# Grouped attention scores on one Trainium2 core: split keys and queries, values one step later, division moved to the output projection

**Profile.** How to read it: one execution, slowest core, us unless ns; L and a number is a source line. 1 busy time by engine, 2 the same in 40 slices (tenths; PEclk the granted TensorE clock), 3 DMA queues, 4 the chain that set the end, 5 groups by cost and what they waited for, 6 DMA issues and landing times.

```text
span 1649.4 us, 31248 instructions
## 1 busy us (share of the span) xinstructions
PE 1541.9 (93%) x8710; PEld 1245.6 (76%) x8711; DVE 1141.7 (69%) x2485; ACT 754.5 (46%) x2298; POOL 410.1 (25%) x441
## 2 busy tenths in 40 slices
PE   4999999986999999979999999999999998989998
PEld 3566666655777777768888888888888887878886
DVE  2667767776488888877777777777777777443353
ACT  2235656651465556544444444444444444323331
POOL 3012222217166666631111111111111111100000
PEclk9999999997999999989999999999999999999999
DMA  5414666337434355537787878787878785434421
GB/s 197 153 58 165 215 237 216 102 115 224 165 97 128 102 172 172 169 113 234 226 281 229 284 231 286 235 283 231 289 243 290 233 290 195 148 116 129 140 70 52
DMA packets 208858, 309.71 MB, mean 188 GB/s; under 512 B 19827, under 2 KB 159635, under 8 KB 204004
## 3 DMA queue, kind: packets, MB, share of 16 engines
q1 hardware_dynamic: 173284, 193.00, 36.6%
q0 software_dynamic: 24528, 84.78, 16.0%
q10 hardware_dynamic: 10928, 30.54, 4.7%
HBM read 249.79 MB, written 58.46 MB: 187 GB/s over the span
## 4 chain that ended last, share of the span: by engine, by line
PE 51%; DMA 2%; issue 1%; SPq 1%; DVE 1%; ACT 0%; POOL 0%; ACTq 0%; DVEq 0%
PE ps L1074 13%; PE ps L1056 7%; PE ps L1065 6%; PE ps L1057 6%; PE ps L1110 4%; PE ps L1112 4%; PE ps L1111 4%; PE ps L1076 3%; DMA cache<-in_k_pages 2%; PE ps L1066 2%; SPq L383 1%; PE ps L1182 0%; PE ps L1169 0%; PE ps L1170 0%; PE ps L1144 0%
## 5 line engine op out<-in xcount | busy, mean ns | idle before, releaser
L768 ACT ACTIVATE p_all<-p_all,negmax 128x544 f32<-128x544 f32 x256 | 191.7, 749 | 343.8 <-DVE negmax L1514 343.7
L1074 PEld LDWEIGHTS ps<-stage,cache 128*128 128x128 f32 x2048 | 248.5, 191 | 63.4 <-DVE stage L1531 24.0
L1074 PE MATMUL ps<-stage,cache 128*128 128x128 f32 x2048 | 275.5, 277 | 16.4 <-issue 12.7
L579 POOL DMA_INDIRECT cache<-in_v_pages,value_rows x120 | 112.6, 938 | 546.8 <-PE ps L1076 469.3
L1514 DVE CUSTOM_DVE_ANT_0 p_all<-ps,mask_all 128x544 f32<-128x544 f32 x256 | 185.0, 723 | 24.8 <-PE ps L1057 7.2
L1056 PE MATMUL ps<-cache,q_all 128*128 128x288 f32 x512 | 168.0, 410 | 3.3 <-DMA cache<-in_k_pages 2.6
L1001 PE MATMUL ps<-w_hi,x_hi 128*128 128x512 f32 x384 | 159.0, 414 | 6.2 <-DVE x_lo L1441 5.2
L1367 DVE TENSOR_TENSOR w_lo<-cache,w_hi 128x1024 fp32r<-128x1024 f32 x94 | 114.7, 1221 | 59.3 <-ACT w_hi L629 57.5
L1065 PE MATMUL ps<-ident,p_all 128*128 128x128 f32 x1024 | 153.7, 273 | 2.1 <-DVE p_all L1522 2.1
L1057 PE MATMUL ps<-cache,q_all 128*128 128x256 f32 x512 | 153.2, 381 | 0.0
L1003 PE MATMUL ps<-w_hi,x_lo 128*128 128x512 f32 x384 | 151.5, 395 | 0.0
(11 more groups left out here) (231 smaller groups left out, 3116.1 us busy)
## 6 DMA issues: line engine op xcount, KB each, us to landing
cache<-in_k_pages SPq DMA_DIRECT2D x512, 128.0 KB
cache<-in_experts SPq DMA_DIRECT2D x16, 1536.0 KB, 7.2
rope_dram<-stage SPq DMA_DIRECT2D x80, 256.0 KB, 2.5
q_all<-rope_dram SPq DMA_DIRECT2D x32, 512.0 KB
arena<-o_dram SPq DMA_DIRECT2D x30, 448.0 KB, 3.9
routed_dram<-arena ACTq DMA_DIRECT2D x47, 256.0 KB, 2.0
wstage<-in_wqkv SPq DMA_DIRECT2D x11, 1024.0 KB, 5.4
o_dram<-acc ACTq DMA_DIRECT2D x4, 2048.0 KB, 12.1
```

The costliest lines, as they stand in the source:

```text
L768: nc.scalar.activation(p_sb[n % RING][:, :], p_sb[n % RING][:, :], ACT.Exp, bias=negmax[:, n % RING:n % RING + 1], scale=-1.0, accum_out=r ...
L1074: mm(bank(6)[:, 0:P], v_sb[slot][:, c, hk * D:(hk + 1) * D], pt_sb[n % 2][:, c * P:(c + 1) * P], start=c == 0, stop=False)
```

**Timings so far.**

- time, median of 3 runs: 1650.51 us (1650.05 to 1650.97)
- the profiled execution: time, span: 1651.09 us, 1649.4 us
- TensorE matmul busy: 1541.9 us (93%)
- TensorE weight load busy: 1245.6 us (76%)
- VectorE busy: 1141.7 us (69%)
- ScalarE busy: 754.5 us (46%)
- GpSimd busy: 410.1 us (25%)
- mean DMA rate: 188 GB/s
- mean granted TensorE clock: 0.983

**Reference program.**

```python
def _L1_cond_ref(x, Wq, Wk, Wv, Wo, q_norm_w, k_norm_w, k_cache, v_cache, block_table, cache_seqlens):
    q, k, v = ...            # projections, rmsnorm and rope of q and k
    k_all = jnp.concatenate([k_cache[block_table].reshape(bsz, L, HK, D), k], axis=1)
    v_all = jnp.concatenate([v_cache[block_table].reshape(bsz, L, HK, D), v], axis=1)
    valid_c = jnp.arange(L)[None, :] < cache_seqlens[:, None]
    scores = jnp.einsum('bqhd,bkhd->bhqk', q, k_all) * SCALE      # after repeating k_all, v_all
    scores = jnp.where(valid[:, None, None, :], scores, -1e+30)
    probs = jax.nn.softmax(scores, axis=-1)
    o = jnp.einsum('bhqk,bkhd->bqhd', probs, v_all).reshape(bsz, seqlen, HQ * D)
    return jnp.einsum('bse,de->bsd', o, Wo)
```

**Change tried.**

- Keys and queries are each split into a rounded part (`fp32r`, a ScalarE copy) and a rest (a subtraction, of keys on VectorE, of queries on GpSimd), which takes the place of the loaded keys or queries. The scores are three `fp32r` products in place of one float32 product. Keys are split four steps (ScalarE) and three steps (VectorE) ahead.
- The values of step i are computed in step i + 1, behind the scores of step i + 3.
- The masks are made by GpSimd.
- VectorE no longer takes the reciprocal of each step's sums nor scales the probabilities. The sums of 32 steps are transposed at once, inverted, stored to DRAM, and the outputs are multiplied by them in the projection: heads are loaded with a broadcast copy of their inverses (one more load of 448 KB a head), and the last group's inverses come in four broadcast loads.
- Outputs of a group are stored in eight DMAs of 256 KB; the loads for the last layer are spread between those of heads.
- In the projection the second head's first groups are taken before the last group of the first head.

```diff
+        key_hi = [part(f"key_hi{i}", 10752 + i * LK, [P, LK]) for i in range(RING)]
+        query_hi = [part(f"query_hi{s}", 10752 + RING * LK + s * NQ_BLK * P, [P, NQ_BLK, P]) for s in range(2)]
...
-        rowsum = sb("rowsum", [P, RING])
+        rowsum = sb("rowsum", [P, 2 * STEPS])
...
+        def load_scale(queue, h, s):
+
+            of = (inverse_dram[h:h + 1, 0:G - 1, :] if isinstance(h, int) else inverse_dram[bass.ds(h, 1), 0:G - 1, :])
+            queue.dma_start(scale_raw[s], of.rearrange("o g t -> o (g t)").to_broadcast([P, (G - 1) * P])).then_inc(head_in[s], DMA)
 
...
+                load_scale(sp, h, s)
 
             for h in range(2, 4):
                 load_head(h, h % 2)
+            sp.wait_ge(inverse_stored, (G + 1) * (BG * DMA))
+            for quarter in range(4):
+                heads_of = slice(quarter * HQ // 4, (quarter + 1) * HQ // 4)
+                sp.dma_start(last_scale[:, heads_of, :].rearrange("p h t -> p (h t)"),
+                             last_dram[heads_of, :].rearrange("(o h) t -> o (h t)", o=1).to_broadcast([P, HQ // 4 * P]))                    .then_inc(last_in, DMA)
             sp.wait_ge(pv_done, G * STEPS)
             sp.wait_ge(x1_stored, DMA)
-            sp.dma_start(la_sb[:, :, LE * LR:AR], w_router).then_inc(lora_in, DMA)
...
+            def query_low(b, slot):
+
+                for half in range(2):
+                    pool.wait_ge(query_hi_done, b * 2 + (half + 1))
+                    part_of = slice(half * NQ_BLK // 2, (half + 1) * NQ_BLK // 2)
+                    nc.gpsimd.tensor_tensor(query_lo[:, slot, part_of, :], q_sb[slot][:, part_of, :], query_hi[slot][:, part_of, :],
+                                            ALU.subtract).then_inc(query_lo_done, 1)
+
             v_rows = v_pages.rearrange("g t n -> (g t) n")
             pool.wait_ge(value_rows_ready, 1)
+            def make_mask(b, slot):
+
+                if b >= 2:
+                    pool.wait_ge(masked_max, (b - 1) * HK)
+                nc.gpsimd.tensor_scalar(mask[slot][:, :], keyidx[:, :], seq_f[:, b:b + 1], MASKED, ALU.is_ge, ALU.mult)\
+                    .then_inc(mask_ready, 1)
+
+            pool.wait_ge(consts_in, N_CONST * DMA)
+            pool.wait_ge(sq_done, ROPE_BLK * G * REP)
+            query_low(0, 0)
+            make_mask(0, 0)
+            make_mask(1, 1)
+            query_low(1, 1)
             for b in range(2, NB):
                 gather_values(b, b % 2)
+                make_mask(b, b % 2)
+                query_low(b, b % 2)
 
...
             rope_out(ROPE_BLK * G - 1, 1, ROPE_BLK * G // 2 - 1)
 
 
-            def exponential(i, n):
+            def exponential(i, n, parity):
                 act.wait_ge(masked_max, i + 1)
 
                 nc.scalar.activation(p_sb[n % RING][:, :], p_sb[n % RING][:, :], ACT.Exp, bias=negmax[:, n % RING:n % RING + 1],
-                                     scale=-1.0, accum_out=rowsum[:, n % RING:n % RING + 1]).then_inc(exp_done, 1)
...
+            def query_high(slot, half, landed=None):
+                if landed is not None:
+                    act.wait_ge(q_in[slot], landed)
+                part_of = slice(half * NQ_BLK // 2, (half + 1) * NQ_BLK // 2)
+                nc.scalar.activation(query_hi[slot][:, part_of, :], q_sb[slot][:, part_of, :], ACT.Copy).then_inc(query_hi_done, 1)
+
+            def key_high(m, n, landed=None, first=False):
+
+                slot, hk = n // HK % 2, n % HK
+                if landed is not None:
+                    act.wait_ge(kq_in[slot], landed)
+                if not first:
+                    act.wait_ge(scores_done, m - (RING - 1))
+                nc.scalar.activation(key_hi[n % RING][:, :].rearrange("p (c k) -> p c k", k=PSIZE),
+                                     k_sb[slot][:, :, hk * PSIZE:(hk + 1) * PSIZE], ACT.Copy).then_inc(key_hi_done, 1)
+
+            def split_ahead(i):
+
+                b, hk = divmod(i + RING, HK)
+                if b < NB:
+                    if hk < 2:
+                        query_high(b % 2, hk, (b // 2 + 1) * DMA if hk == 0 else None)
+                    key_high(i + RING, (i + RING) % (2 * HK), (b // 2 + 1) * K_DMA if hk == 0 else None)
+
+            def store_heads(g, s, part_of):
 
                 act.wait_ge(ot_ready, g * STEPS + STEPS)
-                to = o_dram[g] if isinstance(g, int) else o_dram[bass.ds(g, 1)].rearrange("o d h t -> (o d) h t")
-                act.dma_start(to, ot_buf[s]).then_inc(o_stored[s], DMA)
+                heads_of = slice(part_of * REP, (part_of + 1) * REP)
+                act.dma_start(o_dram[g, :, heads_of, :], ot_buf[s][:, heads_of, :]).then_inc(o_stored[s], DMA)
+
+            def store_inverse(g):
+
+                act.wait_ge(inverse_ready, g + 1)
+                for n in range(BG):
+                    to = inverse_dram[:, g, n * S:(n + 1) * S] if g < G - 1 else last_dram[:, n * S:(n + 1) * S]
+                    act.dma_start(to.rearrange("(k r) t -> k r t", r=REP),
+                                  inverse_t[n * HK:(n + 1) * HK, :].rearrange("k (r t) -> k r t", r=REP)).then_inc(inverse_stored, DMA)
 
             def first_heads(h):
                 for s in range(2):
-                    act.wait_ge(o_stored[s], 4 * DMA)
+                    act.wait_ge(o_stored[s], 4 * HK * DMA)
+                act.wait_ge(inverse_stored, G * (BG * DMA))
                 act.dma_start(o_raw[h].rearrange("p (g t) -> p g t", g=G - 1),
                               o_dram[0:G - 1, :, h, :].rearrange("g d t -> d g t")).then_inc(head_in[h], DMA)
                 act.dma_start(wo_raw[h], wo[:, h, :]).then_inc(head_in[h], DMA)
-
-            def head_split(h, s, landed, free=None):
-                act.wait_ge(head_in[s], landed)
+                load_scale(act, h, h)
+
+            def head_split(h, s, free=None):
+                act.wait_ge(head_scaled, h + 1)
                 if free is not None:
                     act.wait_ge(head_done, free)
                 nc.scalar.activation(wo_hi[s][:, :], wo_raw[s], ACT.Copy)
@@ -799,44 +888,59 @@
 
...
-                st, keys = ps[n % 2], k_sb[slot][:, :, hk * PSIZE:(hk + 1) * PSIZE]
-                mm(st[:, FIRST:512], q_sb[slot][:, hk, :], keys[:, 0:NPP // 2 + 1], start=True, stop=True)
-                last = mm(st[:, 512:FIRST + LK], q_sb[slot][:, hk, :], keys[:, NPP // 2 + 1:], start=True, stop=True)
+                st, half = ps[n % 2], NPP // 2 + 1
+                k_hi, k_lo = key_hi[n % RING], key_lo[:, slot, :, hk * PSIZE:(hk + 1) * PSIZE]
+                q_hi, q_lo = query_hi[slot][:, hk, :], query_lo[:, slot, hk, :]
+                for to, high, low in ((st[:, FIRST:512], k_hi[:, 0:half * PSIZE], k_lo[:, 0:half]),
+                                      (st[:, 512:FIRST + LK], k_hi[:, half * PSIZE:LK], k_lo[:, half:])):
+                    mm(to, q_hi, high, start=True, stop=False)
+                    mm(to, q_lo, high, start=False, stop=False)
+                    last = mm(to, q_hi, low, start=False, stop=True)
                 last.then_inc(scores_done, 1)
 
             def p_transpose(i, n):
-                pe.wait_ge(p_ready, i + 1)
+                pe.wait_ge(exp_done, i + 1)
+                if i >= 1:
+                    pe.wait_ge(pt_dve, i)
+                    pe.wait_ge(pt_act, i)
                 p = p_sb[n % RING]
                 for c in range(LC):
                     dst = bank(4 + c // 2)[:, c % 2 * P:(c % 2 + 1) * P]
                     transpose(dst, p[:, c * P:(c + 1) * P], ident[:, :])
                 transpose(bank(5)[0:S, 2 * P:3 * P], p[:, L:LK], ident[:, :]).then_inc(pt_done, 1)
 
-            def values(i, n, slot, hk, first=False):
+            def values(i):
+                (b, hk), n, slot = divmod(i, HK), i % 2, i // HK % 2
+                if hk == 0:
+                    pe.wait_ge(v_in[slot], b // 2 * DMA + V_FIRST)
+                    if b >= 2:
+                        pe.wait_ge(gathered_in[slot], b // 2 * (LC * DMA))
                 pe.wait_ge(pt_dve, i + 1)
                 pe.wait_ge(pt_act, i + 1)
-                if not first:
+                if i >= 1:
                     pe.wait_ge(ot_ready, i)
                 for c in range(LC):
                     mm(bank(6)[:, 0:P], v_sb[slot][:, c, hk * D:(hk + 1) * D], pt_sb[n % 2][:, c * P:(c + 1) * P],
@@ -1076,33 +1193,37 @@
                 mm(bank(6)[:, 0:P], vn_sb[slot][:, hk * D:(hk + 1) * D], ptn_sb[n % 2][:, :], start=False, stop=True)\
                     .then_inc(pv_done, 1)
 
-            KQ_DMA, V_FIRST = (NPP + 2) * DMA, (NPP + 1) * DMA
-
...
+
+            def sums_transpose(parity):
+
+                transpose(bank(7)[0:STEPS, 0:P], rowsum[:, parity * STEPS:(parity + 1) * STEPS], ident[:, :]).then_inc(sums_turned, 1)
+
+            def attention_step(i):
+                p_transpose(i, i)
+                if i % STEPS == 0 and i:
+                    sums_transpose(1 - i // STEPS % 2)
```

(195 more changed lines are left out.)

30 lines of the change are left out of this document (20 added, 10 removed).

**Predicted.** TensorE was taken to bound the attention. Savings of 44 us (score products) and 10 us (mask), less 15 us for waits (10), splits (3) and inverses (2), gave 39 us saved: 1611 us, range 1590 to 1638 us.

**Outcome.** New time over old: 0.9704, so faster.

The kernel after takes 1601.18 us (median of 4 runs, 1596.78 to 1603.44), the kernel before beside it 1650.28 us (1648.30 to 1650.97): a ratio of 0.9704, with a 95% interval of 0.9688 to 0.9720. That is 49.1 us saved.

The account below looks back on a forecast made before the run.

Parts of the forecast that it names:

- the main cause: Attention: TensorE bounds it, busy 323.94 of 330 us, so cheaper score products save 0.17 us a step, 44 us over 256 steps.
- the term of the product: Attention scores: three rounded products over 544 columns take 0.75 us in place of 0.92 us, 44 us saved over 256 steps.
- The irregular steps: Attention: part of the 0.09 us between 2.58 and 2.67 us a step goes with VectorE's mask, say 10 us saved.
- The fuller engines: Attention: ScalarE and VectorE come to 2.2 to 2.3 us of a 2.41 us step, sometimes holding TensorE up; 10 us charged.
- The strongest way to the slow side: Attention: VectorE or ScalarE sets a step of 2.75 us, time about 1671 us; slower was given 0.05.
- The start: Ahead of the attention's first scores: the splits cost 3 us.
- The projection: Projection: the wait for the last group's inverses costs about 2 us; TensorE still ends last.

**Why the prediction was right, and where its steps missed.**

The forecast was 1611 us (1590 to 1638) with a gain from a cheaper score product; 1601.18 us was measured, 49 us saved and not 39. The direction, the range and the main cause held. The sum came as near as it did partly by luck: two of its terms were mis-sized with opposite signs, and the term of the product came out by another way than it was worked out.

By the medians of runs that add the parts of the change one after the other, starting from the kernel before: masks made by GpSimd save 9.5 us (1649.82 to 1640.32), values one step later 18.8 (to 1621.53), splits and moved division with the product still float32 cost 14.3 (to 1635.84), and the rounded product saves 34.7 (to 1601.18). The kernels before that ran beside these took 1648.22 to 1650.28 us, so a difference of 2 us or less between two of them says nothing.

**The main cause: right, its working only in part.** The forecast said that TensorE ends last in the attention and that three rounded products over 544 columns (0.75 us) in place of one float32 product (0.92 us) save 0.17 us of each of 256 steps, 44 us. The median step went from 2.585 to 2.415 us, which is 0.17 us. With the float32 product alone put back in the kernel after, the step was 2.58 us again and the time 1635.84 us: the product is worth 34.7 us by the medians, 40.3 us in the attention of the traces. It is the largest single part of the 49 us. But the six rounded products took 0.84 us and not 0.75. The rest of the 0.17 us was ahead of them: the first rounded product starts 0.03 us behind the start of the step's last transpose, the float32 one 0.11 us, in the kernel before and in the kernel after with it put back. The forecast did not have this, and that its two misses cancel is luck; why the gap is shorter, no run shows. The Trainium skill, "FP8 and Floating Point Precision", section "TensorE Precision Notes", says that true float32 takes four passes through the array. The trace agrees: at the projection's rate of 0.226 us for a rounded product of 512 columns, four passes over 544 columns would take 0.96 us, an estimate, and the float32 product took 0.92. Three would take 0.72 us, so the six shorter products cost 0.12 us over that rate.

**The irregular steps: the mechanism half right, the size too small.** The forecast gave 10 us for the mask that VectorE no longer makes and took 10 us off for waits on the fuller ScalarE, VectorE and GpSimd, so nothing in sum. Measured: what all steps together exceed the median step by fell from 30 to 8 us, 22 us in sum. The step that failed is leaving out the values taken one step later. In the kernel before, a late mask delayed maximum, exponential, ScalarE's copy and the values of the same step. With only the masks moved to GpSimd the kernel before took 1640.32 us in place of 1649.82; with the values one step later as well, 1621.53 us, and the steps exceeded the median by 1.8 us. With the later values in place the mask matters less: putting it back on VectorE in the kernel after cost 4.3 us.

**The fuller engines: feared too much.** The forecast put ScalarE and VectorE at 2.2 to 2.3 us of a step. Between 1000 and 1330 us they were busy for 260.74 and 279.21 of 330 us, which is 1.91 and 2.04 us of a step of 2.415, and held TensorE for almost nothing: it was busy 328.06 us. The strongest way to the slow side, a step of 2.75 us set by VectorE or ScalarE, did not come about. The price of the splits and of the division moved, within the attention, is 4.8 us (667.3 us with the float32 product and all else of the change, 662.5 us with only masks and values moved), and two single steps of 5.9 and 4.2 us make up all of it. The division had to move for this: the scaling (0.52 us a step) and the reciprocal (0.15) on top of VectorE's 2.04 us would make 2.7 us, more than the step. That is an estimate from the two traces; no run has the rounded product with the scaling left on VectorE.

**The start: right.** Splitting before the first scores was put at 3 us; from the last transpose of rope to the last of the first step's probabilities it went from 7.7 to 10.6 us.

**The projection: the size too small.** The wait for the last group's inverses was put at 2 us. The stage went from 191.4 to 201.4 us. TensorE waited 4.9 us for the last group's first product, as the inverses go to DRAM (issued at 1357.05 us), back in four broadcasts (issued at 1360.96, in use at 1369.04), and through scaling and split; the matmuls behind the wait ran at intervals of 0.43 us in place of 0.23, at a granted clock of 0.50 between 1370 and 1373 us, which is 1.2 GHz. Wait and slow matmuls together are 6.7 us. The four stores and loads had to be costed as a chain of two DMA trips with 2 MB in the second. With the loads issued ahead of that store (on other numbers) the wait went, the stage took 195.6 us and the time was 1593.43 us. The other part of the 10 us is the wait behind GpSimd's addition of the bias, which stands in both kernels: with the slow matmuls behind it 6.3 us before and 9.5 us after, 3.2 us more. The change leaves that addition alone; it falls on another point of VectorE's work.

**Before the attention** the profiled execution after was 3.9 us ahead (719.8 and 723.7 us), in stages that the change leaves alone. The traces of the six other variants of the two kernels reach the same point at 718.3 to 721.6 us, so it is the trace before that is late, by what differs from one execution to another.

So in the traces 64.0 us from the attention, less 2.9 for the start, less 10.0 in the projection, and 3.9 from before, make the 55.1 us between them, of which the medians show 49.1: the profiled execution is the fastest of the kernel after.

**What to carry to other kernels.**

Where TensorE ends last, three rounded products can be cheaper than one float32 product (here 0.17 us of a step of 2.58) if other engines have room for the splits, and here they had it up to 85% busy. Read the saving from one step's start to the next and not from the products alone: half of it lay just ahead of them. Sum the steps that are longer than the usual one, find the instruction that most of them have in common, and ask whether a consumer in the same step can be put one step later: with the masks off VectorE, that gave 19 us (1640.32 to 1621.53) without any less work. A scaling moved behind a stage isn't free at the stage's last block: there the store, the load back and the use are one chain that the next stage waits for.

**What the runs showed of the hardware.**

In these traces a GpSimd instruction with two inputs in SBUF, the on-chip memory of tiles, holds a VectorE instruction with two inputs in SBUF until it has ended. In the kernel after, the subtraction of 896 columns that takes 1.08 us elsewhere took 9.78 us beside GpSimd's 9.32 us and ended 0.95 us after it (1490.97 and 1490.02). With the addition made in eight pieces no VectorE instruction took over 2.18 us, and the pieces together 13.67 us. The same in the kernel before, where it is another of VectorE's subtractions (0.69 us elsewhere), and TensorE waits too:

```profile
1438.32 8.98 POOL L590 TENSOR_TENSOR cache<-cache 128x4096 f32<-128x4096 f32 x1 [56.78 <-DMA cache<-x_dram]
...
1442.14 5.71 DVE L1540 TENSOR_TENSOR wo_lo<-arena,wo_hi 128x512 fp32r<-128x512 f32 x1 [5.01 <-ACT o_hi L798]
...
1448.91 0.50 PE L1110 MATMUL ps<-wo_hi,o_hi 128*128 128x512 f32 x1 [4.40 <-DVE o_lo L1541]
```

In the attention after, GpSimd's subtraction of the queries does the same on a small scale, and its mask (one tensor and a scalar) does not:

```profile
1012.45 2.26 POOL L629 TENSOR_SCALAR mask_all<-keyidx,seq_f 128x544 f32<-128x544 f32 x1
...
1014.44 0.72 DVE L1661 TENSOR_TENSOR key_lo<-cache,key_hi 128x544 fp32r<-128x544 f32 x1
...
1015.97 1.30 POOL L620 TENSOR_TENSOR query_lo<-q_all,query_hi 128x512 fp32r<-128x512 f32 x1 [1.26 <-ACT query_hi L839]
...
1016.86 0.98 DVE L1661 TENSOR_TENSOR key_lo<-cache,key_hi 128x544 fp32r<-128x544 f32 x1
```

From 740 to 1340 us, 61 of VectorE's key subtractions start inside a query subtraction of GpSimd and take 0.96 to 1.28 us, each ending about 0.6 us after GpSimd's end; 29 start inside a mask of GpSimd and take 0.71 to 0.74 us, as beside no GpSimd work at all (0.71 to 0.77). 62 of VectorE's copies out of PSUM, with no input in SBUF, start inside a query subtraction and take their usual 0.42 us. The Trainium skill, "SBUF — State Buffer", section "SBUF: two separate sides", calls the port pair that VectorE and GpSimd share an exclusive lock, held for the whole instruction by the one that starts first. By that rule the trace agrees for the two-input instructions (9.78 us against 1.08); for the mask, which also reads SBUF, the measurement decides, and 29 of 29 subtractions were not held.
